# Scaling the input rows twice in one VectorE pass, and turning them ahead of the plain rows

### What does this kernel compute?

```python
xn = _layernorm(x, axis=-1)              # plain rows
x = x + _L0_attn_ref(xn, ...) + _L0_ffn_ref(xn, ...)

# in _L0_attn_ref, of its x = xn:
h = _layernorm(x, ln1_g, ln1_b)          # normed a second time
h = _rmsnorm(h, rms_in_w)
q = _causal_conv_silu(h @ Wq, conv_q_w)
k = _causal_conv_silu(h @ Wk, conv_k_w)
v = _causal_conv_silu(h @ Wv, conv_v_w)
```

### What was edited?

VectorE multiplies both factors into `rboth`, writes `xs` straight from the input with it, and only then writes `xn`. ScalarE's eight scaling copies are gone. TensorE's order of turns is another, with the plain rows between and behind the mean squares.

```diff
-        rstd = sb("rstd", 2 * TILES)
+        rstd, rboth = sb("rstd", 2 * TILES), sb("rboth", TILES)
...
             act.activation(rstd[:, :], lnw[:, :], ACT.Exp, scale=-0.5).then_inc(rstd_ready, 1)
-            for hf in range(2):
-                act.wait_ge(rstd_ready, 1)
-                for t in range(4 * hf, 4 * hf + 4):
-                    act.wait_ge(xn_ready, t + 1)
-                    ins = act.activation(tiles(xs)[:, t, :], tiles(xn[:, :])[:, t, :], ACT.Copy,
-                                         scale=rstd[:, TILES + t:TILES + t + 1])
-                ins.then_inc(xs_ready, 1)
...
             dve.wait_ge(rstd_ready, 1)
+            link(dve.tensor_tensor(rboth[:, :], rstd[:, 0:TILES], rstd[:, TILES:2 * TILES], ALU.mult))
+            for hf in range(2):
+                for t in range(4 * hf, 4 * hf + 4):
+                    ins = dve.tensor_scalar(tiles(xs)[:, t, :], tiles(xin[:, :])[:, t, :], mv3[:, t, 0:1],
+                                            rboth[:, t:t + 1], ALU.subtract, ALU.mult)
+                ins.then_inc(xs_ready, 1)
             for t in range(TILES):
                 dve.tensor_scalar(tiles(xn[:, :])[:, t, :], tiles(xin[:, :])[:, t, :], mv3[:, t, 0:1],
                                   rstd[:, t:t + 1], ALU.subtract, ALU.mult).then_inc(xn_ready, 1)
...
             pe.wait_ge(cst_loaded, 48)
-            turn_input("xnT", xn[:, :], xn_ready, 4, 0)
             turn_input("xsT", xs, xs_ready, 1, 0)
             turn_input("xsT", xs, xs_ready, 1, 1)
+            rms(0)
+            turn_input("xnT", xn[:, :], xn_ready, 4, 0)
+            rms(1)
             turn_input("xnT", xn[:, :], xn_ready, 4, 1)
-            rms(0)
-            rms(1)
```

### What does the profiler show before the change?

The page is one execution under the profiler, slowest core; times in us unless marked ns, Lnnn a source line. Parts: engine busy times, 40 slices in busy tenths (PEclk is TensorE's granted clock), DMA queues, the critical chain, the costliest instruction groups (busy, mean ns, idle before and its releaser), DMA issues.

```text
span 143.5 us, 4652 instructions; the slowest of 8 cores (141.7 to 143.5 us)
## 1 busy us (share of the span) xinstructions
PE 110.7 (77%) x2023; PEld 68.6 (48%) x2052; DVE 97.8 (68%) x277; ACT 71.1 (50%) x128; POOL 11.8 (8%) x18
## 2 busy tenths in 40 slices
PE   0029699677798999999036477999999999999650
PEld 0027267223367333345036466857777777437410
DVE  0672269975969999999999381303359594998551
ACT  3069765999767666679800012022544563402340
POOL 3000000000000000000000000000050406170300
PEclk9999999999999999999755555589999999999997
DMA  3995000000000049999800000000000000000013
GB/s 103 192 291 181 0 2 0 0 7 0 0 0 5 23 112 217 226 215 224 183 5 5 5 5 0 5 0 5 5 5 5 5 5 0 5 0 0 0 42 104
DMA packets 4211, 7.82 MB, mean 55 GB/s; under 512 B 736, under 2 KB 3168, under 8 KB 3680
## 3 DMA queue, kind: packets, MB, share of 16 engines
q1 hardware_dynamic: 4192, 7.54, 21.9%
HBM read 6.94 MB, written 0.59 MB: 53 GB/s over the span
## 4 chain that ended last, share of the span: by engine, by line
PE 51%; DVE 15%; ACT 14%; issue 9%; POOL 4%; DMA 3%; POOLq 1%; SPq 0%; DVEq 0%; ACTq 0%
PE ps L904 20%; PE ps L1071 6%; PE ps L1041 5%; PE ps L1098 5%; PE ps L944 4%; PE ps L1086 3%; PE ps L909 3%; POOL orr L325 3%; PE ps L1019 3%; DMA xin<-in_x_dram 3%; DVE region_conv L605 2%; DVE region_conv L818 2%; ACT region_norm L380 2%; ACT region_conv L369 2%; DVE region_conv L813 1%
## 5 line engine op out<-in xcount | busy, mean ns | idle before, releaser
L944 PE MATMUL ps<-hid,wdown 128*128 128x512 f32 x36 | 18.5, 632 | 0.0
L605 DVE SCALAR_TENSOR_TENSOR region_conv<-ps,vecs,region_conv 128x506 f32<-128x506 f32 (+2 forms) x24 | 17.0, 737 | 1.2 <-ACT region_conv L363 1.2
L904 PE MATMUL ps<-xnT,wup 128*128 128x512 f32 x36 | 16.6, 614 | 0.0
L480 ACT ACTIVATE region_wu<-ps 128x384 f32<-128x384 f32 x8 | 3.9, 491 | 23.0 <-PE ps L1071 23.0
L395 ACT ACTIVATE hid<-ps 128x512 f32<-128x512 f32 x18 | 10.7, 597 | 5.2 <-PE ps L904 5.1
L904 PE MATMUL ps<-hn,wproj 128*128 128x512 f32 x24 | 11.6, 606 | 1.3 <-DVE hn L591 1.3
L323 POOL TENSOR_TENSOR omr<-oms,small 128x8 f32<-128x8 f32 x4 | 1.2, 295 | 116.7 <-DVE oms L804 116.7
L904 PEld LDWEIGHTS ps<-xnT,wup 128*128 128x128 f32 x36 | 5.5, 189 | 10.4 <-ACT hid L395 9.7
L794 DVE TENSOR_TENSOR inv_turned<-gdiag,ps 128x128 f32<-128x128 f32 x8 | 2.3, 283 | 11.9 <-PE ps L1086 11.9
L909 PE MATMUL ps<-cst,xn 128*128 128x128 f32 x8 | 2.1, 424 | 9.8 <-DVE xn L572 9.8
L1071 PE MATMUL ps<-region_norm,ttb 32*32 32x96 f32 x256 | 8.8, 288 | 0.3
(11 more groups left out here) (143 smaller groups left out, 219.4 us busy)
## 6 DMA issues: line engine op xcount, KB each, us to landing
gates<-scratch_gate_dram SPq DMA_DIRECT2D x4, 512.0 KB, 9.1
region_first<-scratch_gate_dram SPq DMA_DIRECT2D x4, 512.0 KB, 15.5
wup<-in_wup_dram SPq DMA_DIRECT2D x1, 576.0 KB, 7.5
wdown<-in_wdown_dram SPq DMA_DIRECT2D x1, 576.0 KB, 9.0
xin<-in_x_dram SPq DMA_DIRECT2D x2, 256.0 KB, 4.1
out_dram<-xin SPq DMA_DIRECT2D x2, 256.0 KB, 2.4
cst<-in_consts_dram SPq DMA_DIRECT2D x1, 416.0 KB, 5.4
hid<-in_wproj_dram SPq DMA_DIRECT2D x1, 388.0 KB, 5.6
```

Of the source, the lines that this page charges most:

```text
L605: ins = dve.scalar_tensor_tensor(out=to, in0=src, scalar=w, in1=to, op0=ALU.mult, op1=ALU.add)
L904: pe.matmul(bank(*job), lhs, rhs, start=True, stop=True).then_inc(filled(*job), 1)
L944: ins = pe.matmul(bank("yT", hf), wdown[:, m * P:(m + 1) * P], hid[:, n * HALF:(n + 1) * HALF], start=(m == 0), stop=(m == BLKS - 1))
```

### What were the times without the change?

| what | value |
|---|---|
| time, median of 3 runs | 145.59 us (145.53 to 146.22) |
| profiled execution | 145.3 us, span of its slowest core 143.5 us |
| spans of the 8 cores | 141.7 to 143.5 us |
| busy: TensorE / VectorE / ScalarE | 77% / 68% / 50% of the span |
| first stretch with TensorE at work | from 9.79 us |

### What was expected?

Between 8.5 and 20 us no engine is full; one dependent chain through VectorE, TensorE and ScalarE bounds. Second half of hn gains about 0.3 us: 145.59 - 0.3, rounded down slightly, gives 145.2 us, range 144.5 to 146.4.

### Faster or slower?

Slower: a run takes 1.1% more time than it did.

The changed kernel is slower: against the kernel before (145.74 us median of 6 runs) the ratio is 1.011, 95% interval 1.0062 to 1.0159, which is about 147.3 us; the median over its first six runs is 148.34 us. The ratio leaves out runs in which one die stayed behind the other: five of the changed kernel's eight are such, its profiled one among them, and so is the profiled one of the experiment with the mean squares together. The profiled execution took 147.67 us, its slowest core 145.9 us.

What follows compares the result with a forecast made beforehand.

Steps and rivals of the forecast that it cites:

- the scaled rows cost VectorE what the plain ones had cost: VectorE's row writes at the front: first four scaled rows take 1.12 us, as plain ones did, and stand at 9.85 us.
- the product of the factors: Added 128x8 multiply on VectorE ahead of the scaled rows: like the existing one of 0.18 us.
- ScalarE's copies were hidden: ScalarE's eight scaling copies at the front fall away, but were hidden.
- ScalarE would start on the first bank of turned rows 0.7 us earlier: After four turns fill the first bank near 11.0 us, ScalarE starts on it 0.7 us ahead of 11.77.
- the first mean square would end as much earlier: First mean square on TensorE: ends as much earlier as ScalarE's start, 0.7 us, near 14.6 us.
- the projection's pace of 1.14 us: Second mean square, behind the plain turn: starts near 15.4 us, runs at 1.14 us, ends near 16.3.
- the 0.3 forecast: Second half of hn, at 17.99 us before, feeding the projection: gains about 0.3 us.
- The way to slower that was named: TensorE stays slow through second mean square and part of projection, 0.75 us each; near 146.4 us; chance of slower 0.23.
- That passes down the chain: From the second half of hn onward: the gain of about 0.3 us comes off the total of 145.59 us.

Runs made afterwards that it cites:

- the experiment with the mean squares together: Changed kernel with both plain turns moved behind both mean squares, the idle gap kept; 146.1 to 148.52 us in four runs, no ratio formed.

### Why was the prediction wrong?

The main cause of the loss is TensorE's clock at the front, held low by an idle time that the new order made. Before, TensorE turned sixteen tiles and went on into the mean squares nearly without a break, and its clock rose in them, or on two of eight cores in the last turns. In the changed kernel it turns eight, finds no work for 0.57 us while ScalarE squares, and the first mean square (2.07 us) runs slow on every core and the second one (1.72 us) on five of eight, where a projection of the same shape takes 1.14. The clock rose 7.4 to 10.5 us after the row factors (the start of the exponential that makes `rstd`) instead of 4.2 to 7.2. That TensorE had less to do is not the reason: by the rise it had finished 5.0 to 7.5 us of work in the changed kernel and 2.6 to 5.5 before. With the first plain turn moved into the idle time and all else kept, the clock rose at 5.2 to 7.8 us, the ratio to the kernel before went from 1.011 (1.0062 to 1.0159) to 1.0032 (0.9997 to 1.0067), and the result of the first solve, halfway through the kernel, was copied 75.09 us after the row factors, against 76.92 in the changed kernel and 75.08 before. The two intervals still touch; the points in the trace lie far apart.

Point by point:

- That the scaled rows cost VectorE what the plain ones had cost (1.12 us for four), the product of the factors 0.18 us, and that ScalarE's copies were hidden, was right.
- That ScalarE would start on the first bank of turned rows 0.7 us earlier was right: 2.84 us after the row factors instead of 3.49.
- That the first mean square would end as much earlier was wrong for most cores. Its logarithm comes at 6.44 us instead of 6.68 as the mean, 0.24 earlier. The 1.91 us that it took on the slowest core of before stood for a slow clock throughout, but on other cores the clock had risen within it or ahead of it.
- The step that failed is the one that gave the second mean square "the projection's pace of 1.14 us". It took 1.72 us on the slowest core, behind a plain turn that was slow too. (The sum was also off by itself: 15.4 plus 1.14 is 16.5 and not 16.3, which would have left 0.1 us of the 0.3 forecast.) Its logarithm came 9.00 us after the row factors on five cores, and the second tap (ScalarE's take of the second half of the first projection) 0.85 us later than before as the mean, not 0.3 earlier. With both mean squares set side by side and the idle time kept, the logarithms still stood 1.7 us apart; with the idle time filled by three useless turns and the order kept, the tap came back to 11.10 us (11.23 before). So it is the idle time, not the turn between the mean squares, that held the clock down; the turn's place costs about 0.5 us of the tap by order alone.
- The way to slower that was named, a clock that stays low through the second mean square because of the new gap, is what happened; it was put at 146.4 us. What it lacked is a second price: on three of eight cores the clock also fell between 30 and 40 us, where TensorE waits twice for more than a microsecond, which delayed the small matmuls of keys and queries by 1.69 us there. As this was read in executions that the ratio leaves out, its share in the 1.1% is not known. With unused matmuls in those waits no core's clock fell, and TensorE's first stall in the merge products (the small matmuls ahead of the first solve) ended 1.02 us earlier as the mean. In the profiled executions this fall came only in kernels that kept the gap at the front: on 6 of 16 cores of the two that kept the later waits as well (the changed kernel and the one with the mean squares side by side), and on none of 40 cores of the five kernels in which the clock rose early. Why a late rise is followed by a fall on some cores is open.
- "That passes down the chain" held for the loss (1.49 us at the matmuls of keys and queries, 1.58 at the last store) and not for a gain. With the clock raised by unused matmuls ahead of the first turn the tap came 0.91 us ahead of before, and the ratio was still 1.0035 (0.9994 to 1.0076): in the merge products TensorE stands 2 to 6 us on a stall that ends behind the gates' transfers, and what was left there went into one more stall that the added instructions brought. Even with the plain turn in the gap, 0.27 us ahead of before at the second tap and at the matmuls of keys and queries, the first solve came no earlier. How much of a gain of this size a kernel without added instructions could keep was not isolated.

The Trainium skill, "TensorE: Matmul & The Clock Gate", section "What's actually happening", states that a throttled clock is the default and activity releases it; the traces agree, with passes of 0.85 us that become 0.43, which is the step from 1.2 to 2.4 GHz.

### What carries over to other kernels?

Before TensorE's order is changed in the first microseconds of a kernel, look at how long its equal matmuls take there: where they run at half pace, the length of unbroken work ahead of them is part of the schedule, and a piece of off-path work belongs into the gap rather than behind it. Compare all cores, as the clock rises and falls at other places on each, and the slowest one makes the time. An experiment that adds instructions to an engine can cost by itself; a control with as many added instructions at an idle place tells that apart.

### What did the runs show of the hardware that was not expected?

- Turns were enough to fill the gap: three of them, with no matmul added, brought the second tap (ScalarE's take of the second half of the first projection) from 12.08 to 11.10 us. On two cores of the kernel before the clock rose 4.23 and 4.91 us after the row factors, ahead of the first mean square (4.98), when TensorE had run nothing but turns. Four f32 turns take 1.06 us at the low clock and 0.60 at the high one.
- The column of the granted clock reads 1.00 over the first stretch although equal passes take twice as long there. The trace's records of the clock begin only with the rise, so the low clock at the start is seen in the durations, and in where the records begin.
- TensorE's stalls in the merge products lie 127 matmul and weight-load pairs apart, and in the eight traces each of the 216 stalls there and in the first solve ends 1.2 to 1.6 us behind a 16 KiB packet of the queue marked as instruction: the engine waits there for its next piece of program. For the first stall in the kernel before and in the changed one this packet lands 0.5 to 1.2 us behind the last packet of the gates' transfers. Six unused turns more, 12 instructions, put the first stall six matmuls earlier and made a fourth one in the first solve, and the time rose by 0.96% (0.56 to 1.36%). The Trainium skill, "Runtime: NRT & Kernel Launch", section "Instruction fetch mechanics", states that the program is refilled in blocks of 256 instructions by the engine's own transfers; the distance and the packets agree. Where it calls the cost mostly hidden, the first stall of 2 to 6 us, beside transfers of over 200 GB/s, says otherwise.
- In the profiled execution of before, the cores 0 to 3 were granted 0.81 between 60 and 70 us and the cores 4 to 7 0.98 to 1.00. The last activation of the output gate came 1.4 us later on the former (61.6 against 60.2 us after the row factors), yet the first solve was copied at the same time (75.0 and 75.2): the stall took it up.
- In the profiled executions of before and of the changed kernel, all cores are granted half the clock once more: it falls in the first stall of the merge products, or within 0.6 us behind it, and stays down for 17 to 24 us. The 32 matmuls of a solve take 1.50 us there and 0.86 in the later solves.
